# Second attention: the output product as three float32r products of high and low parts that GpSimd makes

## The chip, the cores and the metric

One core of a Trainium2 chip runs the whole program. Its engines are TensorE (PE; its weight loads are listed apart as PEld), VectorE (DVE), ScalarE (ACT), GpSimd (POOL) and SyncE (SP), which issues all transfers here. The metric is the device time of one execution in microseconds (us), as the median of several runs.

## What is computed

Two layers of attention with the same feed-forward after each, on 2 x 1024 tokens of 256 values, all in fp32. The change touches the second attention (16 heads of 128, 4 key heads, a window of 128 tokens), in its last product:

```
x = x + attn_a(layernorm(x))
x = x + ffn(layernorm(x))
q = rope(rmsnorm(h @ wq.T)); k = rope(rmsnorm(h @ wk.T)); v = h @ wv.T      # h = layernorm(x)
scores = einsum('bhqd,bhkd->bhqk', q, k_rep) * scale, masked to 0 <= q - k < 128
out = softmax(scores) @ v_rep                   # [B, S, 16 * 128]
x = x + out @ wo.T                              # wo [256, 2048]: the product that is changed
x = x + ffn(layernorm(x))       # gelu(h @ Wg.T) * (h @ Wu.T) @ Wd.T, Wg, Wu [2048, 256], Wd [256, 2048]
```

## The kernel before

Each engine has its own hand-written program, in order, and they meet at semaphores. The stages are: decoding and transposing the weights; the first attention; the first feed-forward; the second attention; the second feed-forward.

Most products run as float32r in three parts (`split_mm`): a number is a high part (what float32r keeps) and a low part (the rest), and low x high, high x low and high x high are added up in PSUM. The gate and up weights lie in SBUF as `wgh`, `wgl`, `wuh`, `wul` (high and low, each 128 x 2 x 2048), the down weights as `wdh`, `wdl`. The output product of the second attention (`wo_half`) is an exception: an fp32 product of `oT` (attention results, transposed, 16 heads x 128 tokens) with `woT`, which is a part of `wTb`.

The second attention goes over 16 token tiles of 128 (t = 0 to 15). A tile has four passes g = 0 to 3, one for each group of four heads. In a pass TensorE makes the scores of group g (`scores`), one or two of the six projections of the next tile (`project`), transposes the probabilities of the group before (`transpose_p`) and multiplies them with the values (`values`). VectorE makes the maxima of a group (`maxima`), the reciprocals of the sums (`sums`), half of the copy of the transposed probabilities (`prob_pair`, tile `PT`) and, between these, norm and rope for the next tile (`tokens_low`, `rope_k`, `norm_k`, `rope_q`, `norm_q`). ScalarE makes the exponentials (`exps`), scales them (`shares`), copies the other half of `PT` and everything else out of PSUM, `oT` among it (`group_out`). `values` of a group comes one pass after its scores. `wo_half(1)` (heads 8 to 15) runs in pass 1 of the next tile, `wo_half(0)` (heads 0 to 7) in pass 3. VectorE adds each result to `X` (`heads_out`). GpSimd has no work in these tiles. Every engine works through its list in this order, so what delays one entry delays all behind it.

Ahead of tile 0 stands a prologue: GpSimd blanks `kTb`, `vb`, `oT`, `prb`; TensorE projects tile 0; VectorE prepares the rope tables (`ktab`) and works off norm and rope of tile 0 before TensorE transposes `qk`.

SP issues its transfers in one list. When the weights are ready it writes `wdl`, `wdh`, `wgl`, `wul` to DRAM (`wd_keep`, `wlow_keep`), because the second attention puts its own weights in their place, and then loads `bob`, the bias of the first attention, which GpSimd adds to `X` in two instructions (L478). At the end of the second attention SP brings the weights back, `wdl` last, in four quarters behind the last update of `X` (lines 400 to 404); the down products of the second feed-forward wait for each quarter.

The output product and its waits (lines 1465 to 1469):

```
pe.wait_ge(sem("oT"), FROM + ready)
pe.wait_ge(sem(free[0]), free[1])
for h in range(8 * half, 8 * half + 8):
    last = pe.matmul(ps[:, 3, 0:E], oT[:, h, :], woT[:, h, :], start=h == 8 * half, stop=h == 8 * half + 7)
last.then_inc(sem("wo_mm"), 1)
```

## Time and profile before

| | |
|---|---|
| median of 3 runs | 1707.96 us (1705.89 to 1708.24) |
| profiled execution, own time | 1709.61 us |
| its span in the profile | 1707.8 us |
| PE busy | 1549.5 us (91%), 8910 matmuls |
| DVE busy | 1070.1 us (63%) |
| ACT busy | 878.4 us (51%) |
| POOL busy | 77.8 us (5%), 70 instructions |
| L1468, the output product | 528 matmul instructions, 6% of the chain that ended last |
| granted clock, mean | 0.936 of full speed |

The trace cuts the span into stages: decoding and first attention to about 583 us, first feed-forward to 864 us, second attention to 1420 us, second feed-forward to the end. Busy shares are of the whole span, and the stages have different limits. A matmul's duration in a timeline is its whole way through the array; matmuls are pipelined, and the distance between two of them, which the chain gives, is what one costs.

### The profile page before, as it was taken

The numbers are of one execution on the slowest core, as the hardware profiler recorded it, in microseconds if no ns is written. First come the engines' busy times: TensorE is split into PE (matmuls) and PEld (weight loads), VectorE is DVE, ScalarE is ACT, GpSimd is POOL, SyncE is SP. The second block draws the span as 40 slices with busy tenths as digits, with TensorE's granted clock in tenths as the row PEclk, the third lists the DMA queues.
The fourth block names the chain that finished last, engine by engine and source line by source line (L and its number), as shares of the span: only waits on it lengthen the run. The fifth ranks groups of instructions, "written<-read, shape, count | busy, mean of one in ns | idle before, by whom it ended". The sixth has DMA issues, their size and how long they took to land.

```text
span 1707.8 us, 26131 instructions
## 1 busy us (share of the span) xinstructions
PE 1549.5 (91%) x8910; PEld 1219.1 (71%) x8910; DVE 1070.1 (63%) x2877; ACT 878.4 (51%) x1902; POOL 77.8 (5%) x70
## 2 busy tenths in 40 slices
PE   3338999879999899999979999999999989998998
PEld 3235555555554688888868888888888877887887
DVE  7966666347665254344678888888888854333333
ACT  5522666524666322333237777777777763332322
POOL 3330000010000010000310000000000000000000
PEclk9555999977999899999989999999999999999999
DMA  6440000000000310000000000000000031000000
GB/s 224 163 200 1 2 1 2 1 2 1 1 2 1 134 31 1 0 0 0 0 13 1 1 1 1 1 1 1 1 2 1 1 149 50 1 13 14 1 13 13
DMA packets 19966, 44.59 MB, mean 26 GB/s; under 512 B 7552, under 2 KB 17408, under 8 KB 18304
## 3 DMA queue, kind: packets, MB, share of 16 engines
q1 hardware_dynamic: 19840, 42.96, 6.8%
q8 instruction: 73, 1.20, 0.3%
q14 instruction: 53, 0.43, 0.1%
HBM read 27.23 MB, written 15.73 MB: 25 GB/s over the span
## 4 chain that ended last, share of the span: by engine, by line
PE 81%; DVE 11%; issue 4%; ACT 3%; POOL 0%; DVEq 0%; ACTq 0%; POOLq 0%
PE ps L1231 10%; PE ps L1233 10%; PE ps L1232 10%; PE ps L1468 6%; PE ps L1178 6%; PE ps L1494 5%; PE ps L1294 5%; PE ps L1310 4%; PE ps L1323 4%; PE ps L1388 4%; PE ps L1387 3%; PE ps L1385 3%; PE ps L1459 2%; DVE nmax L893 2%; PE ps L1457 2%
## 5 line engine op out<-in xcount | busy, mean ns | idle before, releaser
L893 DVE TENSOR_REDUCE nmax<-ps 128x1 f32<-128x512 f32 (+3 forms) x304 | 192.7, 660 | 102.3 <-PE ps L1297 69.0
L966 DVE TENSOR_TENSOR prod<-gel,ps 128x512 f32<-128x512 f32 x128 | 88.0, 687 | 216.4 <-PE ps L1233 214.9
L590 ACT ACTIVATE prob<-ps 128x1024 f32<-128x1024 f32 (+1 forms) x192 | 152.1, 812 | 98.1 <-PE ps L1313 69.2
L518 ACT ACTIVATE inh<-prod 128x512 fp32r<-128x512 f32 x128 | 80.8, 631 | 219.8 <-DVE prod L966 219.8
L1294 PE MATMUL ps<-kTa,qTa 128*128 128x512 f32 (+3 forms) x384 | 162.3, 471 | 8.8 <-DVE nmax L893 5.4
L619 ACT ACTIVATE gel<-ps 128x512 f32<-128x512 f32 x128 | 76.3, 596 | 164.5 <-PE ps L1233 164.3
L684 ACT ACTIVATE prb<-prb,nmb 128x192 f32<-128x192 f32 x256 | 113.3, 444 | 82.9 <-DVE nmb L1118 82.9
L969 DVE TENSOR_TENSOR inl<-prod,inh 128x512 fp32r<-128x512 f32 x128 | 92.4, 722 | 89.3 <-ACT inh L518 89.3
L1388 PE MATMUL ps<-wdh,inh 128*128 128x256 f32 x512 | 144.8, 283 | 0.0
L1387 PE MATMUL ps<-wdl,inh 128*128 128x256 f32 x512 | 144.8, 283 | 0.0
L1385 PE MATMUL ps<-wdh,inl 128*128 128x256 f32 x512 | 144.4, 282 | 0.0
L1310 PE MATMUL ps<-qTa,kTa 128*128 128x512 f32 (+3 forms) x384 | 129.4, 412 | 4.6 <-ACT prob L590 4.6
L1468 PE MATMUL ps<-wTb,oT 128*128 128x256 f32 x528 | 119.5, 379 | 0.7 <-ACT oT L518 0.7
L1310 PEld LDWEIGHTS ps<-qTa,kTa 128*128 128x128 f32 x384 | 71.5, 197 | 60.6 <-ACT prob L590 41.5
L1294 PEld LDWEIGHTS ps<-kTa,qTa 128*128 128x128 f32 x384 | 83.6, 221 | 37.3 <-DVE nmax L893 33.8
L1231 PE MATMUL ps<-xTh,wgl 128*128 128x512 f32 x256 | 102.3, 400 | 7.8 <-issue 4.4
L1468 PEld LDWEIGHTS ps<-wTb,oT 128*128 128x128 f32 x528 | 97.7, 190 | 13.0 <-ACT oT L518 1.1
L1233 PE MATMUL ps<-xTh,wgh 128*128 128x512 f32 x256 | 102.2, 399 | 0.0
L1232 PE MATMUL ps<-xTl,wgh 128*128 128x512 f32 x256 | 101.6, 397 | 0.0
L1385 PEld LDWEIGHTS ps<-wdh,inl 128*128 128x128 f32 x512 | 97.7, 191 | 5.3 <-DVE inl L969 0.2
L1232 PE MATMUL ps<-xTl,wuh 128*128 128x512 f32 x256 | 101.3, 396 | 0.0
L1231 PE MATMUL ps<-xTh,wul 128*128 128x512 f32 x256 | 101.2, 395 | 0.0
(226 smaller groups left out, 3566.5 us busy)
## 6 DMA issues: line engine op xcount, KB each, us to landing
wb_keep<-wTs SPq DMA_DIRECT2D x1, 5120.0 KB, 18.9
wTb<-wb_keep SPq DMA_DIRECT2D x1, 5120.0 KB, 18.3
wqr<-L_attn_b_wq SPq DMA_DIRECT2D x1, 2048.0 KB, 11.3
wor<-L_attn_b_wo SPq DMA_DIRECT2D x1, 2048.0 KB, 14.2
X<-L_attn_a_x SPq DMA_DIRECT2D x1, 2048.0 KB, 10.3
wd_keep<-wdl SPq DMA_DIRECT2D x1, 2048.0 KB, 6.3
wd_keep<-wdh SPq DMA_DIRECT2D x1, 2048.0 KB, 10.8
wlow_keep<-wgl SPq DMA_DIRECT2D x1, 2048.0 KB, 15.2
```

Source lines behind the costliest of these rows:

```text
L590: act.activation(prob[:, step % 2, 2 * v:2 * v + 2, 0:w], ps[:, 3 + 2 * v:5 + 2 * v, 0:w], ACT.Exp)\
L684: act.activation(v, v, ACT.Exp, bias=nmb[:, g % 2, i:i + 1], scale=-1.0, accum_out=rsb[:, g % 2, i:i + 1]).then_inc(sem("expb"), 1)
L893: dve.tensor_reduce(nmax[:, i, half, h0:h0 + nh], ps[:, 1 + n % 2, 0:nh * w].rearrange("p (h k) -> p h k", h=nh), AX.X, ALU.max, negate=Tr ...
L1231: pe.matmul(o, ll, rh, start=start, stop=False)
L1232: pe.matmul(o, lh, rl, start=False, stop=False)
L1233: return pe.matmul(o, lh, rh, start=False, stop=stop)
L1294: last = pe.matmul(bk, qTa[:, q % 2, h, i * P:(i + 1) * P], kTa[:, half * C:half * C + w], start=True, stop=True)
L1310: last = pe.matmul(bk, kTa[:, j * P:(j + 1) * P], qTa[:, q % 2, 2 * v + h, cc * C + w0:(cc + 1) * C], start=True, stop=True)
L1385: pe.matmul(o, inl[:, st % 3, qs], wdh[:, t, :], start=first and q % 2 == 0, stop=False, skip_group_check=True)
L1387: pe.matmul(o, inh[:, st % 3, qs], wdl[:, t, :], start=False, stop=False, skip_group_check=True)
L1388: last = pe.matmul(o, inh[:, st % 3, qs], wdh[:, t, :], start=False, stop=end and q % 2 == 1, skip_group_check=True)
L1468: last = pe.matmul(ps[:, 3, 0:E], oT[:, h, :], woT[:, h, :], start=h == 8 * half, stop=h == 8 * half + 7)
```

## The change

`wo_half` calls `split_mm` for each head, with high and low parts of `oT` and of `wo`, all made by GpSimd. ScalarE writes `oT` of one group into a buffer of two groups; GpSimd casts it to `oTh` and subtracts to get the low part. `wo`'s high part goes to columns of `wgh` and `wuh` from 512 on, its low part to `woTl`, in place over `woT`. The buffer of `oT` and the low parts of `oT` lie in `wgh` and the last quarter of `wul`. `wgh` and `wuh` are written to DRAM at the start (`whigh_keep`) and reloaded behind the last output product, in three quarters each, with a quarter of `wul` behind them; units 4, 8 and 12 of the second feed-forward wait for a quarter each.

TensorE, second attention, pass 1 of tile 14, the end of the pass before the change:

```order
2931 L1231 MATMUL ps<-wgl,wul 128x512
2932 L1232 MATMUL ps<-wqTl,wul 128x512
2933 L1233 MATMUL ps<-wgl,wul 128x512
2934 L1178 MATMUL ps<-ident,prb 128x128 x6
2935 L1468 MATMUL ps<-wTb,oT 128x256 x8
2936 L1457 MATMUL ps<-PT,vb 128x256
```

A pass with an output half now (the first four of its eight heads; a row names the tensor whose place an operand has, so `wgh` is the low part of `oT` here and `wuh` the high part of `wo`):

```order
3019 L1220 MATMUL ps<-ident,prb 128x128 x6
3020 L1273 MATMUL ps<-wuh,wgh 128x256
3021 L1274 MATMUL ps<-woTl,oTh 128x256
3022 L1275 MATMUL ps<-wuh,oTh 128x256
3023 L1273 MATMUL ps<-wuh,wgh 128x256
3024 L1274 MATMUL ps<-woTl,oTh 128x256
```

Each head is three products instead of one, 24 to a half; nothing else moves on TensorE.

GpSimd, prologue of the second attention and the end of its program, before:

```order
L507 TENSOR_TENSOR wqTl<-wTb,wgl 128x2x512
L512 MEMSET kTb 128x4x128
L512 MEMSET vb 128x1024
L512 MEMSET oT 128x2048
L512 MEMSET prb 128x768
L154 UNCONDITIONAL_BRANCH
```

The same place now:

```order
L536 MEMSET prb 128x768
L538 TENSOR_TENSOR oTh<-ident 128x512
L539 TENSOR_TENSOR wgh<-ident 128x512
L543 CAST wuh<-wTb 128x512
L545 TENSOR_TENSOR woTl<-wTb,wuh 128x512
L543 CAST wuh<-wTb 128x1536
L545 TENSOR_TENSOR woTl<-wTb,wuh 128x1536
L543 CAST wgh<-wTb 128x1024
L545 TENSOR_TENSOR woTl<-wTb,wgh 128x1024
```

The memset of `oT` goes; ten instructions come (a cast and a subtraction of 1024 columns more than shown), and then 65 pairs of cast (L549) and subtraction (L551), four pairs to a tile.

SP, its list from the end of the second attention on, before:

```order
30 L396 DMA wgl<-wlow_keep 128x4096
31 L396 DMA wul<-wlow_keep 128x4096
32 L399 DMA wdh<-wd_keep 128x4096
33 L403 DMA wdl<-wd_keep 128x1024 x4
34 L409 DMA out<-X 128x4x256 x4
```

The same place of SP's list now:

```order
34 L416 DMA wdh<-wd_keep 128x4096
35 L421 DMA wgh<-whigh_keep 128x2x512
36 L421 DMA wuh<-whigh_keep 128x2x512
37 L421 DMA wgh<-whigh_keep 128x2x512
38 L421 DMA wuh<-whigh_keep 128x2x512
39 L421 DMA wgh<-whigh_keep 128x2x512
40 L421 DMA wuh<-whigh_keep 128x2x512
41 L422 DMA wul<-wlow_keep 128x2x512
42 L427 DMA wdl<-wd_keep 128x1024 x4
```

Seven transfers of 512 KB each stand ahead of `wdl` now.

The diff:

```diff
--- before.py
+++ after.py
@@ -164,6 +164,10 @@
 
 
         X = sb("X", [P, TILES + 1, E], F32)
+        s = ExitStack()
+        sb("wgh_head", [P, MLP + C], F32, s)
+        oT = sb("oT", [P, 2, 4, P], F32, s)
+        s.close()
         wgh = sb("wgh", [P, 2, MLP], F32R)
         wgl = sb("wgl", [P, 2, MLP], F32R)
         s = ExitStack()
@@ -250,6 +254,7 @@
         s2 = ExitStack()
         wqTl = sb("wqTl", [P, 2, HB * DB], F32R, s2)
         wkvTl = sb("wkvTl", [P, 2, 2 * KVB * DB], F32R, s2)
+        woTl = sb("woTl", [P, HB, E], F32R, s2)
         s2.close()
         s2 = ExitStack()
         wTb = sb("wTb", [P, 10240], F32, s2)
@@ -288,7 +293,7 @@
         rot = sb("rot", [P, 8, DB], F32, mid)
         sqb = sb("sqb", [P, 2, C], F32, mid)
         vb = sb("vb", [P, CT, C], F32, mid)
-        oT = sb("oT", [P, HB, P], F32, mid)
+        oTh = sb("oTh", [P, HB, P], F32R, mid)
         mid.close()
 
         wqT = wTb[:, 0:4096].rearrange("p (r n) -> p r n", r=2)
@@ -299,6 +304,14 @@
             return kv[:, :, 0:C] if n == 0 else kv[:, :, C:2 * C] if n == 5 else q[:, :, (n - 1) * C:n * C]
 
         woT = wTb[:, 6144:10240].rearrange("p (h n) -> p h n", h=HB)
+        LATE = C
+        wo_early = wgh[:, 0, LATE:LATE + 4 * E].rearrange("p (h n) -> p h n", h=4)
+        wo_late = wuh[:, :, LATE:].rearrange("p r (h n) -> p r h n", h=6)
+        oTl = [wul[:, n, 3 * C:].rearrange("p (h q) -> p h q", h=4) for n in range(2)]
+        oTl += [wgh[:, n, 3 * C:].rearrange("p (h q) -> p h q", h=4) for n in range(2)]
+
+        def wo_high(h):
+            return wo_early[:, h, :] if h < 4 else wo_late[:, (h - 4) // 6, (h - 4) % 6, :]
 
 
         ps = ctx.enter_context(nc.psum_tensor("ps", [P, 8, 512], F32))
@@ -308,6 +321,7 @@
 
         wb_keep = nc.dram_tensor("wb_keep", (P, 10240), F32, kind="Internal").ap()
         wlow_keep = nc.dram_tensor("wlow_keep", (P, 2, 2 * MLP), F32, kind="Internal").ap()
+        whigh_keep = nc.dram_tensor("whigh_keep", (P, 2, 2, MLP), F32, kind="Internal").ap()
         wd_keep = nc.dram_tensor("wd_keep", (P, 2 * NT * E), F32, kind="Internal").ap()
 
 
@@ -373,6 +387,8 @@
             sp.dma_start(wd_keep[:, 0:NT * E], wdh[:, :, :].rearrange("p a b -> p (a b)").bitcast(F32)).then_inc(sem("wd_kept"), 16)
             for i, m in enumerate((wgl, wul)):
                 sp.dma_start(wlow_keep[:, i, :], m[:, :, :].rearrange("p a b -> p (a b)").bitcast(F32)).then_inc(sem("wlow_kept"), 16)
+            for i, m in enumerate((wgh, wuh)):
+                sp.dma_start(whigh_keep[:, i, :, :], m[:, :, :].bitcast(F32)).then_inc(sem("whigh_kept"), 16)
             sp.wait_ge(sem("wdl_kept"), 16)
             sp.dma_start(bob[:, :], bo.rearrange("(a n) -> a n", a=1).broadcast_to([P, E])).then_inc(sem("bo_in"), 16)
 
@@ -392,11 +408,19 @@
 
             sp.wait_ge(sem("proj_mm"), 6 * TILES)
             sp.wait_ge(sem("xT1l"), TILES)
-            for i, m in enumerate((wgl, wul)):
-                sp.dma_start(m[:, :, :].rearrange("p a b -> p (a b)").bitcast(F32), wlow_keep[:, i, :]).then_inc(sem("wlow_again"), 16)
+            for i, m in enumerate((wgl[:, :, :], wul[:, :, 0:3 * C])):
+                low = wlow_keep[:, i, :].rearrange("p (a b) -> p a b", a=2)
+                sp.dma_start(m.bitcast(F32), low[:, :, 0:MLP - C * i]).then_inc(sem("wlow_again"), 16)
             sp.wait_ge(sem("wd_kept"), 16)
             sp.wait_ge(sem("qk_final"), 3 * TILES)
             sp.dma_start(wdh[:, :, :].rearrange("p a b -> p (a b)").bitcast(F32), wd_keep[:, 0:NT * E]).then_inc(sem("wdh_again"), 16)
+            sp.wait_ge(sem("wo_mm"), 2 * TILES + 1)
+            for q in range(1, 4):
+                for i, m in enumerate((wgh, wuh)):
+                    cols = slice(q * C, (q + 1) * C)
+                    sp.dma_start(m[:, :, cols].bitcast(F32), whigh_keep[:, i, :, cols]).then_inc(sem(f"whigh_again{q}"), 16)
+            sp.dma_start(wul[:, :, 3 * C:].bitcast(F32), wlow_keep[:, 1, :].rearrange("p (a b) -> p a b", a=2)[:, :, 3 * C:])\
+              .then_inc(sem("whigh_again3"), 16)
             sp.wait_ge(sem("x_updated"), FROM + DONE_B)
             for q in range(4):
                 w = NT // 4 * E
@@ -508,8 +532,24 @@
                                    ALU.subtract).then_inc(sem("wp_lo"), 1)
 
             pool.wait_ge(sem("x_updated"), FROM + DONE_F)
-            for m in (kTb[:, :, 0, :], vb[:, 2:4, :], oT[:, :, :], prb[:, 1, :, :, :]):
+            for m in (kTb[:, :, 0, :], vb[:, 2:4, :], prb[:, 1, :, :, :]):
                 pool.memset(m, 0.0).then_inc(sem("blank"), 1)
+            none = ident[:, :].rearrange("p (a k) -> p a k", a=1).broadcast_to([P, 4, P])
+            pool.tensor_tensor(oTh[:, 8:12, :], none, none, ALU.subtract)
+            pool.tensor_tensor(oTl[2], none, none, ALU.subtract).then_inc(sem("blank"), 1)
+            pool.wait_ge(sem("whigh_kept"), 32)
+            for k, (lo, hi) in enumerate(((8, 10), (10, 16), (0, 4), (4, 8))):
+                high = wo_early if lo == 0 else wo_late[:, (lo - 4) // 6, (lo - 4) % 6:(lo - 4) % 6 + hi - lo, :]
+                pool.tensor_copy(high, woT[:, lo:hi, :]).then_inc(sem("wo_hi"), 1)
+                pool.wait_ge(sem("wo_hi"), k + 1)
+                pool.tensor_tensor(woTl[:, lo:hi, :], woT[:, lo:hi, :], high.bitcast(F32), ALU.subtract).then_inc(sem("wo_lo"), 1)
+            for n in range(4 * TILES + 1):
+                g = (n + 3) % 4
+                pool.wait_ge(sem("oT"), FROM + n + 1)
+                pool.tensor_copy(oTh[:, 4 * g:4 * g + 4, :], oT[:, n % 2, :, :]).then_inc(sem("o_hi"), 1)
+                pool.wait_ge(sem("o_hi"), n + 1)
+                pool.tensor_tensor(oTl[g], oT[:, n % 2, :, :], oTh[:, 4 * g:4 * g + 4, :].bitcast(F32), ALU.subtract)\
+                    .then_inc(sem("o_lo"), 1)
 
 
         @block.scalar
@@ -662,7 +702,9 @@
             def group_out(n, g):
 
                 act.wait_ge(sem("pvb"), FROM + n + 1)
-                copy(oT[:, 4 * g:4 * g + 4, :].rearrange("p h (b q) -> p h b q", b=2),
+                if n >= 2:
+                    act.wait_ge(sem("o_lo"), n - 1)
+                copy(oT[:, n % 2, :, :].rearrange("p h (b q) -> p h b q", b=2),
                      ps[:, 6:8, 0:E].rearrange("p b (h q) -> p h b q", h=4), "oT")
 
             tokens(0, 0)
@@ -1394,6 +1436,8 @@
                         if st < 2 * NT:
                             if t == 0:
                                 pe.wait_ge(sem("xT_lo"), (2 * i + (n0 + 1 + k)) * 2)
+                            if f == 1 and st < NT and t % 4 == 0 and t:
+                                pe.wait_ge(sem(f"whigh_again{t // 4}"), 48 if t == 12 else 32)
                             pe.wait_ge(sem("gelu"), FROM + g + max(0, st - 1))
                             hidden(wgh, wgl, 2 + st % 2, k, t).then_inc(sem("gate_mm"), 1)
                             pe.wait_ge(sem("prod"), FROM + g + max(0, st - 1))
@@ -1462,10 +1506,16 @@
 
             def wo_half(half, ready, free):
 
-                pe.wait_ge(sem("oT"), FROM + ready)
                 pe.wait_ge(sem(free[0]), free[1])
+                if ready == 1:
+                    pe.wait_ge(sem("wo_lo"), 2)
+                if ready == 3:
+                    pe.wait_ge(sem("wo_lo"), 4)
                 for h in range(8 * half, 8 * half + 8):
-                    last = pe.matmul(ps[:, 3, 0:E], oT[:, h, :], woT[:, h, :], start=h == 8 * half, stop=h == 8 * half + 7)
+                    if h % 4 == 0 and ready - 1 + h % 8 // 4:
+                        pe.wait_ge(sem("o_lo"), ready - 1 + h % 8 // 4)
+                    last = split_mm(ps[:, 3, 0:E], oTh[:, h, :], oTl[h // 4][:, h % 4, :], wo_high(h), woTl[:, h, :],
+                                    h == 8 * half, h == 8 * half + 7)
                 last.then_inc(sem("wo_mm"), 1)
 
             tokens(0, 0)
```

## Rows read from the trace of the kernel before

**Rows 1.** Table of stretches: us, busy of each engine, granted clock, DMA; tile 7
```profile
1118.00:1150.00 32.00, 31.66 (x176) 26.11 (x175) 27.11 (x104) 24.91 (x74) 0.00 (x0) 1.00 0.00 1
```

**Rows 2.** Chain that ended last: start, us, what; an output half and a down product
```profile
1130.93 3.46 PE ps L1468 x16
...
1431.20 0.12 PE ps L1385
```

**Rows 3.** Timeline of TensorE, tile 7: start, us, line, operation, idle before
```profile
1120.25 0.63 PE L1178 MATMUL ps<-ident,qk 128*128 128x128 f32 x4 [0.34 <-ACT qTb L518]
...
1125.47 0.59 PE L1457 MATMUL ps<-PT,vb 128*128 128x256 f32 x2
```

**Rows 4.** Waits from 925 to 1374 us: total us, times, longest
```profile
DVE rcb L1125 <- ACT prb L684: 23.0, 55, 0.9
...
DVE wul L1073 <- ACT wul L518: 15.6, 13, 1.6
```

**Rows 5.** Timeline of ScalarE, tile 7: the shares and two copies of `oT`
```profile
1125.53 1.49 ACT L692 ACTIVATE prb<-prb,rcb 128x192 f32<-128x192 f32 x4
1127.18 0.60 ACT L518 ACTIVATE oT<-ps 128x512 f32<-128x512 f32 x1 [0.16 <-PE ps L1460]
...
1151.73 0.60 ACT L518 ACTIVATE oT<-ps 128x512 f32<-128x512 f32 x1 [0.86 <-PE ps L1460]
```

**Rows 6.** Timeline of VectorE, tile 7
```profile
1124.43 0.54 DVE L1059 COPY PT<-ps 128x384 f32<-128x384 f32 x1
...
1128.15 0.42 DVE L1073 TENSOR_TENSOR wul<-ps,wul 128x256 fp32r<-128x256 f32 x1 [1.23 <-ACT wul L518]
1128.49 0.42 DVE L1015 TENSOR_TENSOR rot<-qk,ktab 128x256 f32<-128x256 f32 x1
...
1151.41 0.17 DVE L1045 TENSOR_SCALAR ssb<-ssb 128x16 f32<-128x16 f32 x1
```

**Rows 7.** Timeline of GpSimd, rope table and weights of the second attention
```profile
606.91 1.29 POOL L492 TENSOR_TENSOR qtab<-qtab,X 128x512 f32<-128x512 f32 x1
...
856.92 1.04 POOL L505 CAST wgl<-wTb 128x1024 fp32r<-128x1024 f32 x1 [13.30 <-PE ps L1233]
858.04 2.41 POOL L507 TENSOR_TENSOR wqTl<-wTb,wgl 128x1024 fp32r<-128x1024 f32 x1
```

**Rows 8.** Timeline of VectorE in the same microseconds
```profile
855.52 0.69 DVE L969 TENSOR_TENSOR inl<-prod,inh 128x512 fp32r<-128x512 f32 x1 [0.70 <-ACT inh L518]
...
858.34 0.69 DVE L966 TENSOR_TENSOR prod<-gel,ps 128x512 f32<-128x512 f32 x1 [2.13 <-PE ps L1233]
...
859.73 1.27 DVE L969 TENSOR_TENSOR inl<-prod,inh 128x512 fp32r<-128x512 f32 x1 [0.70 <-ACT inh L518]
```

**Rows 9.** Timelines of VectorE and TensorE, prologue of the second attention
```profile
867.63 0.67 DVE L1086 SCALAR_TENSOR_TENSOR ktab<-ktab,X 128x512 f32<-128x512 f32 x1
...
883.83 2.98 PE L1178 MATMUL ps<-ident,qk 128*128 128x128 f32 x12 [6.92 <-DVE wul L1073]
```

**Rows 10.** Stretch of the writes to DRAM; GpSimd, VectorE, TensorE behind it
```profile
98.00:118.00 20.00, 3.20 (x13) 2.81 (x14) 18.59 (x59) 1.20 (x2) 7.11 (x5) 0.50 0.99 411
...
119.37 4.57 POOL L478 TENSOR_TENSOR X<-X,bob 128x2048 f32<-128x2048 f32 x1 [14.20 <-DMA bob<-L_attn_a_bo]
...
130.02 1.22 DVE L856 TENSOR_TENSOR qm<-ident 128x1024 fp32r<-128x1024 f32 x1
...
133.50 0.72 PE L1272 MATMUL ps<-identr,qpad 128*128 128x128 f32 x4 [2.25 <-DVE qpad L867]
```

**Rows 11.** Last tile and start of the second feed-forward: TensorE, SP's queue, stretches
```profile
1401.88 1.19 PE L1457 MATMUL ps<-PT,vb 128*128 128x256 f32 x2 [2.01 <-DVE PT L1059]
...
1402.00:1404.00 2.00, 2.00 (x6) 1.17 (x6) 0.00 (x0) 0.82 (x3) 0.00 (x0) 0.50 0.00 0
...
1420.62 1.74 SPq L403 DMA_DIRECT2D wdl<-wd_keep  x4
...
1422.58 0.49 PE L1231 MATMUL ps<-xTh,wgl 128*128 128x512 f32 x1 [1.63 <-DVE xTl L939]
...
1424.00:1426.00 2.00, 2.00 (x10) 1.60 (x10) 1.69 (x13) 0.60 (x1) 0.00 (x0) 1.00 1.02 408
```

## Prediction before the result

> **What bounds the kernel now.** Read the table of stretches first, for one token tile of the second attention (tile t = 7 stands for the fifteen that project a next tile; one takes 32.8 us): TensorE is at work in 31.66 of 32 us at full clock, VectorE in 27.11, ScalarE in 24.91, GpSimd in nothing [rows 1]. The chain of waits then gives the price of the work that is changed: one half of the output product, 8 fp32 products that run as 16 instructions, takes 3.46 us; one float32r product of 256 columns with weights of its own takes 0.12 us [rows 2]. So far TensorE looks like the bound. The timelines of the same tile say that it is not alone. TensorE waits once in the tile, 0.34 us for ScalarE; the value product that follows the first pass starts at 1125.47 [rows 3], and the VectorE copy it needs starts at 1124.43 and is 0.54 long [rows 6]: TensorE came only 0.5 us after its data. On VectorE the list of waits has 23.0 us for ScalarE's exponentials (55 times) and 15.6 us in 13 waits of `tokens_low` [rows 4]. The first follow on VectorE's own maxima and do not shrink when TensorE is faster. Only the second, 1.23 us in this tile [rows 6], hangs on TensorE, and it goes through ScalarE: `oT` is copied at 1127.18 after 0.16 us of waiting for TensorE, right behind the shares, which began at 1125.53 and took 1.49 [rows 5]. If TensorE were done at once, ScalarE could start 0.16 us sooner and no more. **So two loops bound a tile: TensorE's with 32.8 us, and the loop VectorE to ScalarE to VectorE with 32.8 - 0.16 = 32.6 us.** Whatever delays VectorE after the maxima delays the tile.
>
> **The product on TensorE.** 8 x 3 x 0.12 = 2.88 us instead of 3.46: 0.58 us less for a half, 33 halves, 19.1 us if TensorE alone set the end. In the fifteen full tiles the second loop gives only 0.16 of the 1.16 us: **-2.4 us**. In the last tile TensorE waits 2 us at a time for VectorE [rows 11], but its two halves lie behind ready data, so 1.16 us go; in the last half of all, the second four heads now wait for GpSimd, which eats its 0.58: **-1.2 us**.
>
> **The split on GpSimd.** 65 groups of 128x512: a cast and a subtraction. The cast of 128x1024 took 1.04, the subtraction behind it began 0.08 us after that and took 2.41; a GpSimd product of 128x512 took 1.29 [rows 7]. The cast of 128x512 isn't in the trace; it lies between 0.52 (half) and 1.04, and I take 0.57, the half with some fixed part. That is 0.07 + 0.57 + 0.08 + 1.29 = 2.0 us from `oT` ready to low part ready. For TensorE this is in time: `oT` of the first pass is ready at 1127.18 + 0.60, its low part at about 1129.8, and the heads that use it come after 1130.93 + 1.44 [rows 5, 2]. What it costs is VectorE. In the feed-forward before, VectorE's subtraction `inl`, both inputs in SBUF, took 0.69 us with GpSimd idle and 1.27 when it met GpSimd's subtraction of 858.04 to 860.45: it ended about 0.55 us after GpSimd did. `prod`, one input in PSUM, took its 0.69 in the middle of the same GpSimd instruction [rows 7, 8]. I read this as: a VectorE operation on two SBUF tensors stands still until GpSimd's instruction is over. The Trainium skill says the same ("SBUF — State Buffer", section "Who interferes with whom"): the port pair the two engines share is locked for a whole instruction, and a VectorE instruction with two SBUF inputs contends with a GpSimd one that reads SBUF. By that rule, with which these rows agree, this change pays on VectorE what it saves on TensorE; without it the sum would be the fourth case below.
>
> Where do the four splits of a tile fall on VectorE? (1) After the first pass `oT` is ready at 1127.78, so GpSimd subtracts from 1128.50 to 1129.79. VectorE's `rope_k` starts at 1128.49 [rows 6]: four operations on SBUF pairs, then the maxima of the next pass. Whichever is first, VectorE stands for one subtraction: **+1.3 us**. (2), (3) After the second and third pass the cast meets at most the end of a rope or norm operation and waits itself; the subtraction falls beside the maxima, which read PSUM. 0. (4) After the fourth, VectorE is the earlier engine: its `norm_q` chain starts at 1151.41 [rows 6], small operations on SBUF pairs, and `oT` is ready within a microsecond of it. The subtraction stops the chain for 1.3 us, and the cast may for part of 0.57: **+1.5 us**. The next maxima follow this chain directly. Together 2.8 us a tile, 15 tiles: **+42 us**. Bounds: none of it (0) up to every split stopping VectorE in full, 4 x 1.95 x 15 = 117 us; I take the two that the timeline shows.
>
> **wo's parts.** After the feed-forward GpSimd now runs two subtractions of 128x512 for blanking and 4096 columns of cast and subtraction: 1.9 us + 4 x (1.04 + 0.08 + 2.41) = 16 us, less 1.8 for the memset of `oT` that goes. Beside them VectorE runs `ktab`, `rope_k`, `norm_k` and `rope_q`, nearly all on SBUF pairs, from 867.63 on, and TensorE waits 6.92 us for it before the first transposes at 883.83 [rows 9]. VectorE and GpSimd would take turns, so all of GpSimd's time counts but what lies beside VectorE's reductions and waits (some 4 us): **+10.5 us**, between 0 and 16.
>
> **The extra 4 MB at the start.** `whigh_keep` is written ahead of `bob` on SP's queue. The writes there moved 411 GB/s; 4.19 MB take 10 us, so `bob` lands 10 us later, and GpSimd's 4.57 us bias addition starts at about 129.4 rather than 119.37. Then VectorE stood idle; at 129.4 it is in the paddings (an operation on `ident` twice starts at 130.02) for which TensorE waits 2.25 us at 133.50 [rows 10]: **+4.3 us**, 0 if the transfers are slower than 300 GB/s and `bob` comes after the paddings.
>
> **The reload before the second feed-forward.** Seven transfers, 3.67 MB, now stand on SP's queue ahead of the four of `wdl`. SP issued these at 1420.62, an addition after the last output product, so at about 1420 it can issue the seven. The first down product runs at 1431.20, 11 us later [rows 2, 11]. At the 408 GB/s of the stretch after the issue 4.19 MB take 10.3 us, with some 1.5 us to start (my estimate from the issue and the stretch) 11.8: a wait of 0.6, and with pieces of 2 KB instead of 4 KB I take **+1 us**; 10 us if they halve the rate. The high parts are wanted no earlier than the fifth unit and come first: 0.
>
> **Sum.** -2.4 - 1.2 + 42 + 10.5 + 4.3 + 1 = +54.2 us. The profiled execution took 1709.61; the median is 1.65 less. 1763.8 there, **1762 us** as a median.
>
> **The rivals.** *The clock falls too.* TensorE now waits about 1.2 us before the first value product and 1.7 before the second in each tile (a tile is 2.65 us longer and has 1.16 us less work, 3.8 us of waits in all). After a wait of 2.01 us the granted clock was 0.50, which is 1.2 GHz; after one of 1.63 us the products kept the short durations of 2.4 GHz [rows 11]. If it falls once a tile, the 2 us of the row alone cost 1 us, its neighbours as much again, and the second pass has no slack to hide them: 15 x 1.6 = 24 us more, 1786. *Only one collision a tile* (the splits slide into VectorE's waits once the rhythm is new): 15 x 1.4 = 21 us less, 1741. *No lock that matters*, VectorE's loop alone: -2.4 - 1.2 + 1 = -2.6, 1705, no change. *Faster:* the place is `tokens_low`. If ScalarE's shares are not what holds `oT` (they could move up with their input), the 1.23 us there shrink by all of TensorE's 1.16, and the small operations are not stopped. It decides as soon as VectorE loses less than 1.16 us in a tile. -19.1 + 1 = -18, 1690. For it speaks that TensorE is at 99% and nothing else; against it the 0.16 us. *The change doesn't deliver 0.12 us a product:* the row of 0.12 has the same shape and new weights each time, so I leave this out.
>
> **How the numbers follow.** The forecast 0.52 (1745 to 1778 by its own bounds), the clock 0.13, one collision 0.20, no lock 0.07, faster 0.08. The range 1730 to 1790 holds the first three. A measurement of this kernel tells about 0.2% (3.4 us) from no change. Slower by more: 0.52 + 0.13 + 0.20 and a little of the no-lock case, 0.86; within 0.2%: 0.06; faster: 0.08.
>
> **What the next profile shows.** Right: an output half of 2.9 us on TensorE; tiles of 35 to 36 us; VectorE rows of `rot<-qk,ktab` and `rqt<-rq` with single ones over 1.2 us, waits of TensorE for `PT` that weren't there; GpSimd some 8 us busy a tile; the first tile begins some 15 us later. Wrong: tiles of 31.6 us (the faster case) or 32.6 (no lock), or TensorE waiting for `oTl`, which no case here has.

## The result: slower by 2.5 per cent, and the profile after

| | before | after |
|---|---|---|
| median | 1707.76 us | 1749.58 us (1744.32 to 1755.06, 4 runs) |
| ratio | | 1.0247 (95% interval 1.0209 to 1.0285) |
| profiled execution | 1709.61 us | 1752.99 us |
| PE busy | 1549.5 us | 1536.4 us |
| POOL busy | 77.8 us | 238.3 us |

TensorE has 13 us less to do and the program takes 42 us more. The spans of the two profiled executions, cut at the same five events:

| stage, us | before | after | difference | forecast |
|---|---|---|---|---|
| start to the transposes of the padded queries | 133.5 | 137.8 | +4.3 | +4.3 |
| to the first gelu of the first feed-forward | 455.2 | 454.1 | -1.1 | 0 |
| to the first scores of tile 0 | 300.6 | 308.7 | +8.1 | +10.5 |
| to the last scores | 517.1 | 551.5 | +34.4 | +39.0 |
| to the last update of `X` and the end | 301.4 | 299.1 | -2.3 | +0.4 |

Of the 1.2 us forecast for the last tile, half lies ahead of the last scores and half behind them, which makes the 39.0 and 0.4. The second stage, in which no edit below changes an engine's work, took between 448.0 and 455.4 us in the fourteen profiles of this document, so a few us there say nothing.

**The output half on TensorE** costs what was forecast. Timeline of TensorE after, a value product, the first three of the 24 products, the last one, and the value product behind them (start, us, line, operation, idle before):

```profile
1153.46 0.67 PE L1501 MATMUL ps<-PT,vb 128*128 128x256 f32 x2 [1.48 <-DVE PT L1101]
...
1158.72 0.36 PE L1273 MATMUL ps<-wuh,wgh 128*128 128x256 f32 x1
1158.92 0.28 PE L1274 MATMUL ps<-woTl,oTh 128*128 128x256 f32 x1
1159.04 0.28 PE L1275 MATMUL ps<-wuh,oTh 128*128 128x256 f32 x1
...
1161.49 0.28 PE L1275 MATMUL ps<-wuh,oTh 128*128 128x256 f32 x1
1163.03 0.67 PE L1501 MATMUL ps<-PT,vb 128*128 128x256 f32 x2 [1.27 <-DVE PT L1101]
```

The products start 0.12 us apart, the half takes 2.9 us instead of 3.46 [rows 2]. But both value products now wait for VectorE's copy of the probabilities, where TensorE waited 0.34 us in the whole tile [rows 3]. The same shows in the table of stretches (one tile of 35 us; columns as in [rows 1]) and in the list of waits from 925 to 1400 us:

```profile
1127.50:1162.50 35.00, 31.81 (x194) 26.31 (x194) 30.39 (x105) 25.58 (x76) 8.99 (x8) 1.00 0.01 1
```

```profile
ACT prb L726 <- DVE nmb L1160: 118.3, 54, 3.4
PE ps L1501 <- DVE PT L1101: 38.1, 27, 1.8
```

TensorE is at work for 31.81 of 35 us, against 31.66 of 32; VectorE went from 27.11 to 30.39 and GpSimd from 0 to 8.99. The fifteen full tiles take 526.2 us instead of 493.4 (between VectorE's writes of `rqs`), 35.1 each instead of 32.9.

**Why VectorE takes longer.** Timelines of GpSimd and VectorE after, the splits behind the fourth and behind the first pass:

```profile
1145.95 0.61 POOL L549 CAST oTh<-oT 128x512 fp32r<-128x512 f32 x1 [5.89 <-ACT oT L558]
1146.64 1.30 POOL L551 TENSOR_TENSOR wgh<-oT,oTh 128x512 fp32r<-128x512 f32 x1
1155.90 0.61 POOL L549 CAST oTh<-oT 128x512 fp32r<-128x512 f32 x1 [7.96 <-ACT oT L558]
1156.59 1.53 POOL L551 TENSOR_TENSOR wgh<-oT,oTh 128x512 fp32r<-128x512 f32 x1
```

```profile
1146.11 0.48 DVE L785 TENSOR_SCALAR rq<-rqt 128x16 int32<-128x16 int32 x1
...
1146.84 1.13 DVE L788 SCALAR_TENSOR_TENSOR rqt<-rqt,ssb 128x16 f32<-128x16 f32 x1
...
1148.42 0.17 DVE L788 SCALAR_TENSOR_TENSOR rqt<-rqt,ssb 128x16 f32<-128x16 f32 x1
...
1156.56 0.41 DVE L1057 TENSOR_TENSOR rot<-qk,ktab 128x256 f32<-128x256 f32 x1
1156.89 1.52 DVE L1058 TENSOR_TENSOR rot<-qk,ktab 128x256 f32<-128x256 f32 x1
```

The first of the two operations on `rqt`, 16 elements a row and 0.17 us long in the next round of the same chain, takes 1.13: it starts 0.20 us after GpSimd's subtraction and ends when that does (1147.97 against 1147.94). The cast stopped the one before until 1146.59. `rot` starts within the other subtraction and ends 0.3 us behind it. It is not this tile alone. Groups by form, 957 to 1350 us, after (count, then busy us and mean ns):

```profile
L1058 DVE TENSOR_TENSOR rot<-qk,ktab 128x256 f32<-128x256 f32 x11 | 14.5, 1314 | 0.0
L788 DVE SCALAR_TENSOR_TENSOR rqt<-rqt,ssb 128x16 f32<-128x16 f32 x24 | 11.9, 495 | 0.8
```

and the same two operations before:

```profile
L1016 DVE TENSOR_TENSOR rot<-qk,ktab 128x256 f32<-128x256 f32 x12 | 5.0, 418 | 0.0
L746 DVE SCALAR_TENSOR_TENSOR rqt<-rqt,ssb 128x16 f32<-128x16 f32 x27 | 4.7, 175 | 0.9
```

One of every three `rqt` operations is long, hence a mean of 495 ns. The Trainium skill ("SBUF — State Buffer", section "Who interferes with whom") has the lock for two SBUF inputs against a GpSimd instruction that reads SBUF, and for `cast` and `tensor_scalar` in a mode with two ports. The trace agrees with the first, 0.17 to 1.13 us; the second agrees with two `tensor_scalar` operations, `xn` in experiment 3, 0.41 to 1.33, and `rqs` in experiment 4, 0.17 to 0.66.

**The prologue and the start.** Timelines after; GpSimd, VectorE, TensorE ahead of tile 0, and then at the start of the program:

```profile
876.71 3.77 POOL L545 TENSOR_TENSOR woTl<-wTb,wuh 128x1536 fp32r<-128x1536 f32 x1
...
885.93 2.35 POOL L545 TENSOR_TENSOR woTl<-wTb,wuh 128x1024 fp32r<-128x1024 f32 x1
```

```profile
877.02 3.74 DVE L1058 TENSOR_TENSOR rot<-qk,ktab 128x256 f32<-128x256 f32 x1
...
882.24 2.71 DVE L1060 TENSOR_TENSOR qk<-qk,rot 128x512 f32<-128x512 f32 x1
```

```profile
895.91 2.98 PE L1220 MATMUL ps<-ident,qk 128*128 128x128 f32 x12 [14.76 <-DVE wul L1115]
```

```profile
130.61 5.13 POOL L502 TENSOR_TENSOR X<-X,bob 128x2048 f32<-128x2048 f32 x1 [24.57 <-DMA bob<-L_attn_a_bo]
```

```profile
131.42 4.95 DVE L906 CAST qpad<-qkv 128x512 fp32r<-128x512 f32 x2
```

```profile
137.84 0.72 PE L1314 MATMUL ps<-identr,qpad 128*128 128x128 f32 x4 [6.44 <-DVE qpad L909]
```

A `rot` of 0.42 us took 3.74 beside one subtraction; TensorE waits 14.76 us ahead of tile 0 instead of 6.92 [rows 9]. At the start the bias addition of GpSimd came 11.2 us later than before and fell on VectorE's paddings, which stood until it was over: 6.44 us of waiting instead of 2.25 [rows 10].

**The end.** The first down product, then, from the table of stretches, the time from the first issue of the reload to the landing of the first quarter of `wdl`, and what the granted clock did next:

```profile
1479.85 0.58 PE L1427 MATMUL ps<-wdh,inl 128*128 128x256 f32 x1 [3.42 <-DMA wdl<-wd_keep]
```

```profile
1465.20:1479.72 14.52, 9.59 (x44) 7.42 (x43) 9.57 (x33) 5.83 (x9) 0.00 (x0) 1.00 0.94 344
...
1480.00:1483.00 3.00, 3.00 (x14) 2.90 (x15) 0.00 (x0) 0.00 (x0) 0.00 (x0) 0.50 0.56 225
```

TensorE waits 3.42 us for `wdl` and then runs at 1.2 GHz for 3.4 us. The stage is shorter than before all the same. The reason lies in the kernel before, in the middle of its second feed-forward:

```profile
1561.36 0.49 PE L1231 MATMUL ps<-xTh,wgl 128*128 128x512 f32 x1 [1.91 <-issue]
...
1564.85 0.80 PE L1231 MATMUL ps<-xTh,wgl 128*128 128x512 f32 x1 [2.53 <-issue]
```

TensorE stopped twice for nothing that the profile shows, once where its loop of two rounds branches back and once three products later, and the granted clock fell behind it. The changed kernel has neither stop. Experiments 11 and 12 take this up.

### The profile page after: what moved, and what is told of

The parts are those of the page before. It is cut to its first block, busy times and chain, and to the rows that moved or that the text cites. A ratio compares the mean times of both kernels' runs of the same rounds, so it can differ in the third digit from the quotient of the medians.

```text
span 1751.2 us, 26870 instructions
## 1 busy us (share of the span) xinstructions
PE 1536.4 (88%) x9174; PEld 1211.1 (69%) x9174; DVE 1121.2 (64%) x2877; ACT 875.2 (50%) x1902; POOL 238.3 (14%) x209
## 4 chain that ended last, share of the span: by engine, by line
PE 52%; DVE 25%; ACT 14%; issue 7%; DMA 1%; POOL 0%; SPq 0%; DVEq 0%; POOLq 0%; ACTq 0%
PE ps L1273 8%; PE ps L1275 7%; PE ps L1274 7%; ACT prb L726 6%; PE ps L1336 5%; PE ps L1352 4%; PE ps L1365 4%; PE ps L1427 3%; PE ps L1430 3%; PE ps L1429 3%; ACT prb L734 2%; DVE nmax L935 2%; PE ps L1220 2%; DVE qk L1059 2%; DVE rot L1058 2%
## 5 line engine op out<-in xcount | busy, mean ns | idle before, releaser
L549 POOL CAST oTh<-oT 128x512 fp32r<-128x512 f32 x65 | 56.8, 874 | 426.1 <-ACT oT L558 426.1
L1336 PEld LDWEIGHTS ps<-kTa,qTa 128*128 128x128 f32 x384 | 85.1, 225 | 37.1 <-DVE nmax L935 33.6
L1429 PEld LDWEIGHTS ps<-wdl,inh 128*128 128x128 f32 x512 | 98.2, 192 | 4.7
```

The costliest lines, as they stand in the source:

```text
L1336: last = pe.matmul(bk, qTa[:, q % 2, h, i * P:(i + 1) * P], kTa[:, half * C:half * C + w], start=True, stop=True)
L1429: pe.matmul(o, inh[:, st % 3, qs], wdl[:, t, :], start=False, stop=False, skip_group_check=True)
```

## The experiments

There are three questions: is it GpSimd's reading beside VectorE that costs the 33 us; is the rest what the steps say; and what would the product alone have given? The column of tiles is the time of the fifteen full tiles in each kernel's profile (493.4 before, 526.2 in the changed kernel); the ratio is to runs of the kernel before made with them:

| kernel | tiles, us | median | ratio to before (95% interval) |
|---|---|---|---|
| e1 splits beside the fp32 product | 524.8 | 1740.31 | 1.0197 (1.0173 to 1.0222) |
| e4 as e1, memsets | 493.1 | 1705.58 | 0.9995 (0.9978 to 1.0011) |
| e2 product without splits | 489.5 | 1709.30 | 1.0022 (1.0006 to 1.0037) |
| e3 splits gated | 492.6 | 1715.97 | 1.0066 (1.0042 to 1.0089) |
| e5 bias load first | 525.6 | 1744.98 | 1.0243 (1.0220 to 1.0265) |
| e6 gated, `wo`'s parts earlier | 492.7 | 1706.28 | 1.0010 (0.9995 to 1.0024) |
| e7 all mended | 492.7 | 1695.97 | 0.9947 (0.9927 to 0.9967) |
| e8 tokens first | 488.5 | 1693.92 | 0.9926 (0.9909 to 0.9943) |
| e10 e7, gate behind `xn` | 489.7 | 1693.24 | 0.9937 (0.9924 to 0.9950) |
| e9 e8, gate behind `xn` | 488.5 | 1691.61 | 0.9931 (0.9917 to 0.9945) |
| e11 before and 48 waits | 492.7 | 1698.36 | 0.9946 (0.9931 to 0.9961) |
| e12 before and 120 waits | 492.7 | 1697.33 | 0.9948 (0.9930 to 0.9967) |

**1. The split alone, beside the fp32 product.**

```diff
+            for n in range(4 * TILES):
...
+                pool.wait_ge(sem("oT"), FROM + n + 1)
...
+                pool.tensor_copy(slot[:, 0, at], src).then_inc(sem("o_hi"), 1)
+                pool.wait_ge(sem("o_hi"), n + 1)
+                pool.tensor_tensor(slot[:, 1, at], src, slot[:, 0, at].bitcast(F32), ALU.subtract).then_inc(sem("o_lo"), 1)
...
+                if n >= 4:
+                    act.wait_ge(sem("o_lo"), n - 3)
```

> The kernel before, with its fp32 product, plus the split alone: for each of 64 groups GpSimd casts 128x512 of oT and subtracts, into columns of wgh and wuh that nothing uses here (so the second feed-forward computes with other weights), and ScalarE waits four groups back. TensorE's work is unchanged. Theory (a VectorE operation on two SBUF tensors stands still beside a GpSimd operation that reads SBUF, and VectorE's order is a bound of the tile): VectorE loses 1.1 us in rope_k and about 1.3 in norm_q, a tile takes 34.9 us instead of 32.8, in all 1738 to 1742 us. Rival (the new kernel is slow because TensorE's output product waits for parts made late, or because of the reloads): 1708 us.

Measured 1740.31 us, 34.6 more than before. TensorE's work is that of the kernel before, and the fifteen tiles take 524.8 us, nearly the 526.2 of the changed kernel. What the tiles lose, they lose to the splits.

**4. The same GpSimd time without reading.** In place of the cast and the subtraction of experiment 1, with the same waits:

```diff
+                pool.memset(wgh[:, g // 2, at].bitcast(F32), 0.0).then_inc(sem("o_hi"), 1)
+                pool.wait_ge(sem("o_hi"), n + 1)
+                pool.memset(wuh[:, g // 2, at].bitcast(F32), 0.0).then_inc(sem("o_lo"), 1)
```

> The kernel before plus two GpSimd memsets of 128x1024 for each of 64 groups, at the place of the split, about 2 us together like cast and subtraction, but they only write SBUF (into the gate and up weights, so the second feed-forward computes with zeros). Theory (what VectorE's two-input operations wait for is GpSimd's reading): no long rows of rot or rqt, 1708 us; at most the tensor_scalar operations with one SBUF input get longer, 0.3 us a tile, 1713. Rival (any GpSimd instruction on SBUF stops VectorE): 1740 us or more.

Measured 1705.58 us, no change. GpSimd and VectorE in the same microseconds:

```profile
1151.97 0.95 POOL L519 MEMSET wgh<- 128x1024 f32 x1 [7.40 <-ACT oT L527]
```

```profile
1151.86 0.18 DVE L757 SCALAR_TENSOR_TENSOR rqt<-rqt,ssb 128x16 f32<-128x16 f32 x1
...
1152.49 0.17 DVE L757 SCALAR_TENSOR_TENSOR rqt<-rqt,ssb 128x16 f32<-128x16 f32 x1
```

The chain that a subtraction stopped for a microsecond runs through a memset untouched. So for operations with two inputs in SBUF it is not GpSimd being busy that costs, but that it reads from SBUF. One kind of operation is stopped by a memset all the same, `rqs`, a `tensor_scalar` with one input. Its durations (shortest, median, longest, ns) before and in e4, and the memset beside the longest (that `rqs` ran from 1382.81 to 1383.47):

```profile
L1051 DVE TENSOR_SCALAR rqs<-rq x64: 154/167/170, 889.9 to 1383.8; 64x8 f32<-64x8 f32 x64
...
L1062 DVE TENSOR_SCALAR rqs<-rq x64: 162/167/657, 890.2 to 1383.8; 64x8 f32<-64x8 f32 x64
...
1382.50 0.95 POOL L521 MEMSET wuh<- 128x1024 f32 x1
```

In the other tiles where it met a memset it took 0.34 to 0.43 us and ended with it. That costs the tiles nothing here (493.1 us).

**2. The product without the splits.**

```diff
-            for n in range(4 * TILES + 1):
...
-                if n >= 2:
-                    act.wait_ge(sem("o_lo"), n - 1)
-                copy(oT[:, n % 2, :, :].rearrange("p h (b q) -> p h b q", b=2),
+                copy(oTh[:, 4 * g:4 * g + 4, :].rearrange("p h (b q) -> p h b q", b=2),
```

> The changed kernel without the 65 splits: ScalarE writes the high part itself in the copy that it makes anyway, and the low part is one zero tile, so the low part of the attention results is left out. TensorE's work is that of the changed kernel. Theory (VectorE to ScalarE to VectorE is a second loop of 32.6 us, so the shorter product gives at most 0.2 us a tile): tiles of 32.5 to 32.7 us, with the start, the prologue and the reload of the changed kernel 1719 us (1715 to 1724). Rival (TensorE alone bounds the tile, the second loop has more slack than read): tiles of 31.7 us, 1704 us.

Measured 1709.3 us, tiles of 32.6 on the mean. The tiles fell as expected: of the 1.16 us that TensorE saves in a tile, 0.26 arrive (489.5 instead of 493.4), and TensorE now waits for VectorE's `PT` instead, 0.3 to 0.8 us in each tile, where it never did before. The total came 10 us lower than expected. Its profile puts 4.3 us of excess at the start and 9 in the prologue, as after, and its second feed-forward has no stop at the branch. That is worth 7 of the 10 us by experiments 11 and 12.

**3. The splits, moved by waits.**

```diff
+                if n % 4 == 3 and n < 4 * TILES - 1:
+                    pool.wait_ge(sem("nmb"), FROM_MORE["nmb"] + (n + 1) * 4 + 1)
                 pool.tensor_copy(oTh[:, 4 * g:4 * g + 4, :], oT[:, n % 2, :, :]).then_inc(sem("o_hi"), 1)
+                if n % 4 == 0 and n < 4 * TILES:
+                    pool.wait_ge(sem("nmb"), FROM_MORE["nmb"] + (n + 1) * 4 + 1)
                 pool.tensor_tensor(oTl[g], oT[:, n % 2, :, :], oTh[:, 4 * g:4 * g + 4, :].bitcast(F32), ALU.subtract)\
```

> The changed kernel with two more waits on GpSimd: after the first pass the subtraction waits for the first of the next four maxima, after the fourth pass cast and subtraction wait for the first of the next tile's maxima. Then both lie beside VectorE operations that read PSUM. Theory of the collisions: the long rows of rot<-qk,ktab and rqt<-rqt,ssb go, tiles of 32.6 to 33.2 us, 1720 us (1714 to 1728). Rival (what costs is that the low parts come late for TensorE): TensorE now waits for them, no gain, 1749 us or more.

Measured 1715.97 us, 33.6 less than after with the same work on each engine. The tiles take 492.6, still 3.1 more than without splits. Where the rest sits, GpSimd and VectorE:

```profile
1165.51 0.61 POOL L551 CAST oTh<-oT 128x512 fp32r<-128x512 f32 x1 [9.55 <-DVE nmb L1164]
1166.20 1.30 POOL L555 TENSOR_TENSOR wgh<-oT,oTh 128x512 fp32r<-128x512 f32 x1
```

```profile
1166.32 1.33 DVE L1045 TENSOR_SCALAR xn<-X,mean,rstd 128x256 f32<-128x256 f32 x1
```

The maxima, which read PSUM, pass; `xn`, one SBUF tensor with two columns, stood until the subtraction was over (0.41 us in e2). Experiments 9 and 10 move the subtraction off it.

**5. The bias loaded ahead of the new 4 MB.**

```diff
-            for i, m in enumerate((wgh, wuh)):
-                sp.dma_start(whigh_keep[:, i, :, :], m[:, :, :].bitcast(F32)).then_inc(sem("whigh_kept"), 16)
             sp.wait_ge(sem("wdl_kept"), 16)
             sp.dma_start(bob[:, :], bo.rearrange("(a n) -> a n", a=1).broadcast_to([P, E])).then_inc(sem("bo_in"), 16)
+            for i, m in enumerate((wgh, wuh)):
+                sp.dma_start(whigh_keep[:, i, :, :], m[:, :, :].bitcast(F32)).then_inc(sem("whigh_kept"), 16)
```

> The changed kernel with the load of bob moved ahead of the two writes to whigh_keep on SP's queue; nothing else. Theory (the 4.2 MB ahead of bob push GpSimd's bias addition into VectorE's paddings of the first attention): bob lands near 119 us, GpSimd's addition meets an idle VectorE, the first transposes of qpad run at 133.5 us instead of 137.8, in all 4.3 us less than the changed kernel, 1745 us. Rival (these transposes are late for another reason): still 137.8, 1749 us.

Measured 1744.98 us. GpSimd and TensorE at the start:

```profile
120.05 4.56 POOL L502 TENSOR_TENSOR X<-X,bob 128x2048 f32<-128x2048 f32 x1 [14.07 <-DMA bob<-L_attn_a_bo]
```

```profile
133.59 0.51 PE L1314 MATMUL ps<-identr,qpad 128*128 128x128 f32 x4 [2.26 <-DVE qpad L909]
```

The 6.44 us are 2.26 again, 4.2 us at that place; the intervals of e5 and after overlap, so the total alone does not show it.

**6. `wo`'s parts in the last chunk of the first feed-forward (with e3's gates).**

```diff
+            def wo_part(lo, hi, high, free, units):
+                pool.wait_ge(sem(free), done + units)
+                pool.tensor_copy(high, woT[:, lo:hi, :]).then_inc(sem("wo_hi"), 1)
...
+            wo_part(0, 2, wo_early[:, 0:2, :], "gate_mm", 8)
+            project_part(3)
+            wo_part(2, 4, wo_early[:, 2:4, :], "gate_mm", 12)
...
```

> The gated split (e3) with wo's high and low parts made during the last chunk of the first feed-forward, in eight pieces as columns come free, instead of in the prologue. Theory: there VectorE waits two thirds of its time, so it costs at most 1 us; the prologue is 8 to 9 us shorter (first scores of the second attention about 27.5 us after the last gelu stage as in the kernel before): 1707 us. Rival (GpSimd in the feed-forward holds up inl and through it TensorE): the feed-forward grows by what the prologue loses, 1716 us.

Measured 1706.28 us, 9.7 less than e3. The first scores come 301.4 us after the first gelu, against 308.5 in e3. TensorE, first transposes of `qk`, and VectorE beside such a split in the feed-forward:

```profile
884.88 2.98 PE L1246 MATMUL ps<-ident,qk 128*128 128x128 f32 x12 [6.76 <-DVE wul L1141]
```

```profile
834.40 1.10 DVE L1037 TENSOR_TENSOR inl<-prod,inh 128x512 fp32r<-128x512 f32 x1 [0.70 <-ACT inh L584]
```

`inl` is stopped there too, 1.10 us instead of 0.69, but the stage up to the first scores is 7.1 us shorter than in e3 all the same.

**7. Everything mended.** Beside e6 and e5, SP loads each quarter of `wdl` ahead of the quarters of `wgh` and `wuh`, and the low products of four heads come last:

```diff
+                    for h in range(first, first + 4):
+                        pe.matmul(o, oTh[:, h, :], woTl[:, h, :], start=h == 8 * half, stop=False)
+                        pe.matmul(o, oTh[:, h, :], wo_high(h), start=False, stop=False)
+                    if n:
+                        pe.wait_ge(sem("o_lo"), n)
+                    for h in range(first, first + 4):
+                        last = pe.matmul(o, oTl[h // 4][:, h % 4, :], wo_high(h), start=False, stop=h == 8 * half + 7)
```

> e6 plus: bob loaded first, wdl's quarters ahead of the high parts of the same quarter in the reload, and in the output product the four low x high products of a group behind its eight others, so that a low part may come 0.96 us later. The theory adds its terms up: -4.3 (start), -3.4 (reload), -0.2 a tile (TensorE's waits for GpSimd, 4.7 us in all in e3): 1697 us (1694 to 1702). Rival (a loop of 32.8 us remains whatever is mended): 1703 us or more.

Measured 1695.97 us, 0.5 per cent below the kernel before. The 3.4 us for `wdl` are gone, and the clock stays at 2.4 GHz there. The later place of the low products took away what TensorE waited for GpSimd in e3, 4.7 us in all, and waits for `PT` came instead (9.0 us in e3, 12.5 now); the tiles stayed at 492.7. So the 0.2 us a tile did not arrive; that the 1697 us were met all the same is owed to the reload, which gave back 5 us, clock included, and not 3.4.

**8. Transposed tokens ahead of the values** on TensorE, and ScalarE's copy of them ahead of that of `oT`.

```diff
-                    values(k, 3, (u - 1) % CT)
                     if ahead:
+                        pe.wait_ge(sem("PT0"), k + 1)
                         tokens(t + 2, u % 2)
+                    values(k, 3, (u - 1) % CT)
```

> e7 with the transposes of the tokens ahead of the values of group 3 on TensorE, and their copy ahead of the copy of oT on ScalarE. VectorE's tokens_low then no longer waits for the value product and for one copy. If VectorE to ScalarE to VectorE is the loop that bounds a tile, it gets 0.5 to 0.7 us shorter and the tile with it: 32.0 us, 1688 to 1692 in all. Rival (TensorE's own 31.7 plus its waits is the bound): tiles stay at 32.5, 1697 us.

Measured 1693.92 us. A typical tile takes 32.45 us instead of the 32.0 expected. The chain that ended last names TensorE nearly throughout, yet at two places in a tile TensorE comes to its data just as VectorE has them ready. Here is the value product behind an output half: its piece of the chain in e8, VectorE's copy of `PT` ahead of it, then the same product behind an fp32 half in the kernel before and behind a float32r half in e3:

```profile
1130.47 0.67 PE ps L1528 x2
...
1129.79 0.54 DVE L1128 COPY PT<-ps 128x384 f32<-128x384 f32 x1
```

```profile
1134.38 0.43 PE ps L1457 x2
```

```profile
1144.55 0.43 PE ps L1505 x2
```

In e8 the copy ends at 1130.33, 0.14 us ahead of the product, and the pair of products takes 0.67 us. In the timelines of the kernel before and of e3 the copy ends 0.50 and 0.47 us ahead, and the pair takes 0.43 behind either kind of half. So the 0.24 us are the price of a `PT` that is only just there. The same holds at the value product behind the moved tokens, another 0.24.

**9 and 10. The gate behind `xn`**, once on e8 and once on e7.

```diff
-                if n % 4 == 3 and n < 4 * TILES - 1:
+                if n % 4 == 3 and n // 4 + 3 < TILES:
+                    pool.wait_ge(sem("xn1_ready"), n // 4 + 4)
+                elif n % 4 == 3 and n < 4 * TILES - 1:
```

> The kernel of e8_tokens_first with one wait changed: GpSimd's cast of the fourth group of a tile starts when VectorE has finished `xn` of the tile to come (signal `xn1_ready`), not at the first maximum. In e8 `xn` (128x256 by two columns, all in SBUF) took 1.33 us in all 12 tiles of the grouped table, against 0.41 in e2, because the gate had put the subtraction on it. In e8 the chain runs through TensorE with 32.45 us a tile, 0.8 more than its 31.64 (32.8 less 1.16). Theory: those 0.8 us are short delays at weight loads that need `PT` and `xn` when VectorE is only just done (PEld rows of e8: 5.1 us for ScalarE's `PT`, 7.0 us at the first value product, which before didn't have). With `xn` 0.92 us shorter and `PT` 0.9 earlier they shrink: tiles of 32.0 to 32.2, time 1688 to 1691 us. Rival: the 0.8 us are TensorE's own order, tiles stay at 32.45 and the time at 1694.

> The kernel of e7_all_mended (TensorE's and ScalarE's order as in the changed kernel) with the same one change of the gate as e9_gate_behind_xn. Theory: the 0.22 us by which a tile of e3 and e7 (32.76) was longer than one of e2 (32.54) are the `xn` that stood still; without that the tile is 32.54 again, 15 x 0.22 = 3.3 us less than e7's 1695.97: about 1692.7 us (1691 to 1694.5). Rival: the 0.22 us come from the double buffer of `oT` or from the cast, and the time stays at 1696.

e10: 1693.24 us as expected, tiles 489.7, those of e2. Its row of `xn`, and of the `rot` that after had at 1314 ns:

```profile
L1070 DVE TENSOR_SCALAR xn<-X,mean,rstd 128x256 f32<-128x256 f32 x12 | 4.9, 409 | 0.0
...
L1087 DVE TENSOR_TENSOR rot<-qk,ktab 128x256 f32<-128x256 f32 x12 | 5.0, 419 | 0.0
```

With both gates in place neither of them stands still any more: the whole price of the splits was their place. e9: 1691.61 us, the typical tile unchanged at 32.45, as the rival said, so `xn` was not what held it. The rival's cause, TensorE's own order, is not shown by that: TensorE now waits for VectorE behind the half, and the other value product again starts 0.14 us behind the end of the copy:

```profile
1131.22 0.67 PE L1530 MATMUL ps<-PT,vb 128*128 128x256 f32 x2 [0.30 <-DVE PT L1130]
```

VectorE in turn stood 0.31 us for ScalarE's exponentials just ahead of that copy. Of the 0.8 us over 31.64 in e8, the chain gives 0.24 to each of the two value products, 0.20 to scores that follow values instead of transposes (1.50 instead of 1.30 us), and 0.19 to one projection, 0.9 together. How much of that is TensorE's order, and how much the way over the exponentials to `PT`, stays open.

**11 and 12. The kernel before with its loop at another place.**

```diff
             tokens(1, 1)
+            for _ in range(48):
+                pe.wait_ge(sem("wp_lo"), 6)
```

> The kernel before, and 48 more waits in TensorE's program that are long satisfied (for `wp_lo`, each reached already), just ahead of the first transposes of `qk`, where TensorE waits 6.92 us for VectorE anyway; no other work. It moves the code of the second feed-forward within TensorE's program. In the traces of the kernel before and of e1 and e4 (same TensorE program) TensorE stops twice for nothing the profile shows in the middle of the second feed-forward, at the branch back of its loop (1.9 and 2.5 us before), and the clock falls behind it; in all kernels with the 24-product half neither is there, and the stage is up to 7 us shorter. Theory: the stops depend on where the loop lies in the program; with another place they change in size or go, 0 to 8 us less than before (1698 to 1706). Rival: they belong to the fp32 products or to the order of work, and both stops stay at 3.8 to 4.4 us together.

> As e11_waits_48, with 120 waits instead of 48: a second place of the same loop. Theory: the stops change again; if they are gone the second feed-forward takes about 274 us from its first gate product to its last update of X instead of 281, and the time is 1697 to 1700 us. Rival: as in e11, 1704 to 1706, or 1 to 2 us more if 120 waits outlast TensorE's 6.92 us of idle time.

Measured 1698.36 and 1697.33 us: 8.4 and 9.5 less than before, for waits that hold nothing up. In both profiles the two stops are gone and the second feed-forward takes 274.3 us from its first product to the last update of `X`, against 281.2 before, 274.2 in e7, and 279.4 after (of which 3.4 are the wait for `wdl` and 1.7 the 3.4 us at half the clock). So the stops depend on where the loop lies in TensorE's program. Why they are there was not tried. The Trainium skill ("Advanced Engine Details and Errata", section "ISA Cache") says that an engine's instructions come in blocks of 256; that would fit two stops close together, but no run here shows the size of a block.

## Why the prediction was right, and where its sizes were not

**What bounds a tile, and the product: -2.4 and -1.2.** Right in kind: e2 gives -3.9 in the fifteen tiles instead of -2.4, as the second loop ends 0.26 us before TensorE's and not 0.16; 0.6 of the 3.9 lie in the first tile, which is as short in e11 and e12, where the product is the old one. For the last tile, the profiled executions at first speak against the forecast: from VectorE's last write of `rqs` to the last update of `X` it takes 36.47 us instead of 36.22. But the granted clock was lower there. Here are the stretches of before and after, then of e5, which has the changed kernel's instructions there, and of e11, which has the old ones (the number behind the five engines is the clock):

```profile
1383.83:1420.05 36.22, 30.70 (x149) 23.99 (x148) 11.95 (x62) 17.90 (x59) 0.00 (x0) 0.91 0.20 87
1428.74:1465.21 36.47, 29.15 (x162) 23.75 (x163) 12.03 (x61) 18.08 (x58) 9.40 (x10) 0.86 0.12 51
1417.85:1451.21 33.36, 26.04 (x162) 21.07 (x163) 11.88 (x62) 17.85 (x58) 9.43 (x10) 0.95 0.13 56
1385.26:1419.87 34.61, 29.09 (x149) 22.75 (x148) 11.87 (x61) 17.88 (x59) 0.00 (x0) 0.95 0.21 90
```

At the same clock of 0.95 the new tile is 1.25 us shorter, which is the step; what the profile of the changed kernel adds to it is 3.4 us more at half the clock. The first wait for `PT` in this tile grew from 2.08 to 4.29 us, but it is as long in e5, where the tile is the shorter one. Of the 34.4 us of the stage up to the last scores, 32.8 are the fifteen tiles, 0.8 lie in the last tile, which is this clock, and 0.8 ahead of the first, where e11 has them too. The last half of all gains nothing, as forecast: from the last value product to the transposes behind the half it takes 4.61 us instead of 4.63, with 1.12 us of waiting for the last low part. The half itself is worth what the step said, 2.9 us instead of 3.46.

**The collisions: +42.** The mechanism and both places are as forecast; passes 2 and 3 show no stopped VectorE operation. The size was too large. Measured 526.2 - 489.5 = 36.7 us, 2.45 a tile instead of 2.8, and 1.2 us of the 36.7 lie in tile 2 alone, where the clock fell. The step took a whole subtraction for each place. The operation that stands still would have taken its own time in any case: `rot` 1.52 - 0.42 = 1.1 instead of 1.3, and 0.31 + 0.96 = 1.27 for the cast and the subtraction in `norm_q` instead of 1.5.

**`wo`'s parts: +10.5.** The terms written down, 16 less 1.8 less 4, make 10.2. Measured +8.1 (e6 takes 7.1 of them away). The two engines took turns as forecast, and more of GpSimd's time (869.43 to 888.28) lay beside VectorE's reductions and waits than the 4 us assumed.

**The start: +4.3.** Measured 4.3, and 4.2 come back in e5.

**The reload: +1.** The step that failed. The wait was to be 0.6 us and is 3.42, and the fall of the clock behind it costs 1.7 more, 5.1 in all. The sum had 4.19 MB up to the end of the first quarter of `wdl`, at 408 GB/s and with 1.5 us to start: 11.8 us from the first issue to the landing. It took 14.52 us, and at 344 GB/s 5.0 MB moved in them. So the transfers behind the first quarter, which the sum left out, had moved 0.8 MB beside it, 2.0 us at 408 GB/s; the rest is a lower rate. The eleven transfers landed in the order of their issue, but bytes of the later ones had moved beside those of the earlier. e7, with the first quarter of `wdl` ahead, has no such wait.

**What no step had: -6.9.** The stops of the kernel before at its branch. Without them the change costs 43.4 + 6.9 = 50.3 us in the profiled executions, near the 54.2 of the sum. That it is so near is in part luck: the collisions (5.3 us), `wo`'s parts (2.4) and the fifteen tiles' gain (1.5) were forecast too dear, the reload 4.1 us too cheap.

**The rivals.** The clock did not fall once a tile: waits of 1.2 to 1.8 us left it at 1.00, but for 3.4 us behind one of 1.81 us in tile 2. One collision a tile is out, both are in every tile. That no lock matters is refuted by e1 and e3. The faster case was to decide when VectorE loses less than 1.16 us in a tile; e10 is that case, with a loss of nothing, and its tiles gain 0.25 us each, not 1.16, since VectorE's loop ends 0.26 us earlier. What would show the forecast wrong, TensorE waiting for a low part of `oT`, appears only in the last half, where the step had it, and in e3.

## What to carry to other kernels

Before work is put on an idle GpSimd, ask not how busy it is but which VectorE operations run in those microseconds. One that reads two SBUF tensors stands still until GpSimd's reading instruction is over, if that one came first; a `tensor_scalar` or a cast of one SBUF tensor did so too, the `tensor_scalar` even beside a memset. Beside operations that read PSUM the same work is free, and one wait can move it there. When a change shifts an engine's program, compare it with a kernel whose program is only shifted: here that alone was worth 0.5 per cent, most of what the mended change seemed to bring (e9 to 0.9931, e12 to 0.9948, with intervals that overlap). What is left of the gain shows in the tiles, 488.5 us in e9 against 492.7 in e12.

## What the runs showed of the hardware

- A VectorE operation of 128x16 with two SBUF inputs grew from 0.17 to 1.13 us beside one GpSimd subtraction, and kept its time beside a memset of 0.95 us. A `tensor_scalar` of 128x256 grew from 0.41 to 1.33 beside a subtraction, and one of 64x8 from 0.17 to 0.66 beside a memset.
- GpSimd's cast of 128x512 to float32r takes 0.61 us alone and up to 1.50 when VectorE came first: the turns go both ways.
- A pair of fp32 value products takes 0.43 us when its data were copied 0.3 us or more ahead, behind an fp32 or a float32r product alike, and 0.67 when the copy ended 0.14 us ahead.
- Eleven transfers of 512 KB on one queue landed in the order of their issue, and by the landing of the eighth, 14.5 us after the first issue, 5.0 MB had moved, not the 4.19 MB of eight.
- TensorE stopped for 1.9 and 2.5 us without a cause in the profile around a loop's branch back in the kernel before, and for 1.8 to 2.1 us in e1 and e4, whose TensorE programs have one wait more; not with 48 or 120 more waits ahead of the loop.
